# Edge encoding of a graph network: stacked fp32r parts in one product, features loaded for seven tiles at once

**Trace summary.** The page is one execution under the profiler, slowest core; times in us unless marked ns, Lnnn a source line. Parts: engine busy times, 40 slices in busy tenths (PEclk is TensorE's granted clock), DMA queues, the critical chain, the costliest instruction groups (busy, mean ns, idle before and its releaser), DMA issues. The chain is left out here.

```text
span 4112.1 us, 85427 instructions
## 1 busy us (share of the span) xinstructions
PE 3232.5 (79%) x20257; PEld 2744.8 (67%) x20257; DVE 3231.3 (79%) x12476; ACT 2083.2 (51%) x4904; POOL 2425.1 (59%) x2972
## 2 busy tenths in 40 slices
PE   2999999999588888599999739992006777677786
PEld 1999999999577777477777527771004666566675
DVE  4677787788677777477777789996668999888887
ACT  0344444444377777566555416664443666554444
POOL 1878888888366566366666213335771333477776
PEclk7999999999799999799999869996558999899999
DMA  1576665554334544355555228886775888767775
GB/s 57 101 121 122 124 123 123 123 123 123 122 142 180 180 180 180 118 149 147 147 146 147 75 78 251 253 254 194 224 218 176 266 267 262 240 209 224 223 234 175
DMA packets 567390, 699.01 MB, mean 170 GB/s; under 512 B 95498, under 2 KB 509478, under 8 KB 556908
## 3 DMA queue, kind: packets, MB, share of 16 engines
q1 hardware_dynamic: 431852, 519.22, 41.3%
q0 software_dynamic: 78592, 122.93, 14.4%
q10 hardware_dynamic: 56448, 51.41, 3.7%
HBM read 493.09 MB, written 257.72 MB: 183 GB/s over the span
## 5 line engine op out<-in xcount | busy, mean ns | idle before, releaser
L838 PE MATMUL bank<-mlp_x_high,w 128*128 128x256 f32 x1568 | 439.3, 280 | 0.0
L839 PE MATMUL bank<-mlp_x_low,w 128*128 128x256 f32 x1568 | 438.9, 280 | 0.0
L840 PE MATMUL bank<-mlp_x_high,w 128*128 128x256 f32 x1568 | 438.6, 280 | 0.0
L1270 PE MATMUL bank<-w_res,main_xT 128*128 128x256 f32 x1560 | 405.8, 391 | 0.0
L899 ACT CAST mlp_x_high<-bank 128x512 fp32r<-128x512 f32 x196 | 114.9, 586 | 573.0 <-PE bank L851 570.2
L1886 POOL TENSOR_TENSOR sc_res<-sc_rows,bl_all 128x256 f32<-128x256 f32 x196 | 151.0, 770 | 333.2 <-ACT sc_rows L659 333.2
L1707 POOL TENSOR_TENSOR gc_msg<-gc_h,score 128x256 f32<-128x256 f32 x196 | 121.4, 619 | 366.2 <-PE bank L1748 225.7
L2024 PE MATMUL bank<-w_gcn,gn_aggT 128*128 128x256 f32 x784 | 226.9, 414 | 112.1 <-DVE gn_y L2061 111.6
L1270 PEld LDWEIGHTS bank<-w_res,main_xT 128*128 128x128 f32 x1560 | 274.6, 196 | 48.1 <-issue 3.2
L838 PEld LDWEIGHTS bank<-mlp_x_high,w 128*128 128x128 f32 x1568 | 295.3, 188 | 0.0
L840 PEld LDWEIGHTS bank<-mlp_x_high,w 128*128 128x128 f32 x1568 | 294.7, 188 | 0.0
(11 more groups left out here) (455 smaller groups left out, 11884.8 us busy)
## 6 DMA issues: line engine op xcount, KB each, us to landing
main_xin<-x SPq DMA_DIRECT2D x39, 1280.0 KB
out<-main_y SPq DMA_DIRECT2D x39, 1280.0 KB
x_src<-mlp_xs SPq DMA_DIRECT2D x196, 128.0 KB
state<-mlp_rows SPq DMA_DIRECT2D x196, 128.0 KB
gs_xs<-x_src SPq DMA_DIRECT2D x196, 128.0 KB
h_src<-gs_h SPq DMA_DIRECT2D x196, 128.0 KB
gc_h<-h_src SPq DMA_DIRECT2D x196, 128.0 KB
gc_own<-state SPq DMA_DIRECT2D x196, 128.0 KB, 3.2
```

The costliest lines, as they stand in the source:

```text
L838: pe.matmul(out_ap, high, x_high[:, q, c, :], start=c == 0, stop=False)
L839: pe.matmul(out_ap, high, x_low[:, q, c, :], start=False, stop=False)
L840: ins = pe.matmul(out_ap, low, x_high[:, q, c, :], start=False, stop=c == 2 * FC - 1)
L1270: pe.matmul(to, xT[:, k.body_slot, w, c, :], m.w_res[:, c, :], start=c == 0, stop=False)
```

**Timings so far.**

| what | value |
|---|---|
| time, median of 3 | 4108.95 us (4107.95 to 4110.39) |
| profiled execution: its own time / its span in the trace | 4114.06 us / 4112.1 us |
| TensorE busy over the span | 3232.5 us (79%) |
| VectorE busy over the span | 3231.3 us (79%) |
| ScalarE busy over the span | 2083.2 us (51%) |
| GpSimd busy over the span | 2425.1 us (59%) |
| mean granted TensorE clock | 0.913 of full speed |

**Computes.**

```python
h = (x @ W.T).reshape(n, H, D)                       # H = 8, D = 32
h_src, h_dst = h[src], h[dst]
alpha = jnp.einsum('ehd,hd->eh', h_src, a_src) + jnp.einsum('ehd,hd->eh', h_dst, a_dst)
enc = jax.nn.relu(edge_attr @ edge_W.T + edge_b).reshape(-1, H, D)   # edge_attr: 25000 x 3
alpha = alpha + jnp.sum(enc * h_dst, axis=-1)
alpha = jnp.where(alpha >= 0, alpha, 0.2 * alpha)
# softmax over the edges of each destination, then the weighted sum of h_src
```

**Patch.** The weights and the features of the edge encoding are stacked three times on partitions 0 to 3, 32 to 35 and 64 to 67, the rest of the 68 rows being zero. A copy to fp32r rounds all of them; then rows 32 to 35 of the weights and rows 64 to 67 of the features are overwritten by the rests (value less rounded part). One fp32r product over 68 rows then sums rounded x rounded, rounded features x weights' rest, and features' rest x rounded weights. The features come for seven tiles at once, in three transfers into one of two buffers, instead of one transfer a tile; ScalarE rounds and VectorE subtracts once for each seven tiles. In the stage that prepares the weights, a memset comes ahead of all loads, four small loads and two VectorE instructions are added.

```diff
--- before.py
+++ after.py
@@ -46,6 +46,7 @@
 RING = 7
 UNROLL = 2 * RING
 LONG = 2 * UNROLL
+ENC_ROWS = 2 * 32 + EDGE_FEAT + 1
 TILES = -(-EDGES // (P * LONG)) * LONG
 EPAD = TILES * P
 BLOCKS = 2
@@ -222,14 +223,14 @@
     m.bias_mid, m.bias_gain = sb("bias_mid", [P, FEAT]), sb("bias_gain", [P, 2])
     m.w_src = sb("w_src", [P, FC, FEAT + HEADS])
     m.w_dst = sb("w_dst", [P, FC, FEAT + HEADS])
-    m.w_enc = sb("w_enc", [EDGE_FEAT + 1, FEAT])
+    m.w_enc = sb("w_enc", [ENC_ROWS, FEAT], F32R)
     m.wv = sb("wv", [P, FC, FEAT])
     m.w_gcn = sb("w_gcn", [P, FC, FEAT])
     m.w_res = sb("w_res", [P, FC, FEAT])
     rows = ("b2", "bias", "bv", "bl", "q_row", "k_row")
     m.b2, m.bias, m.bv, m.res_bias, m.q_row, m.k_row = (sb(n + "_all", [P, FEAT]) for n in rows)
     m.bias_mv, m.bias_var_eps, m.qk_bias = sb("bias_mv", [P, 2]), sb("bias_var_eps", [P, 1]), sb("qk_bias", [P, 1])
-    names = ["ident_done", "load_done", "dve_chain", "parts_done", "parts_in", "masked", "prod_done", "res_ready", "mean_done", "mid_ready", "row_done", "rank_zero"]
+    names = ["ident_done", "load_done", "dve_chain", "parts_done", "parts_in", "masked", "prod_done", "res_ready", "mean_done", "mid_ready", "row_done", "rank_zero", "enc_zero", "enc_high"]
     ctx, s = phase(nc, "weights", names)
     with (ctx, nc.Block() as block):
         def tmp(name, shape, dt=F32):
@@ -251,11 +252,13 @@
 
         def column(ap):
             return ap.rearrange("(c p) o -> p (c o)", p=P)
+        enc_raw = tmp("enc_raw", [ENC_ROWS, FEAT])
         loads = [
             (w1[:], chunks(d.L0_W1)), (w2[:], chunks(d.L0_W2)), (m.b2[:], d.L0_b2.partition_broadcast(P)), (m.b1[:], column(d.L0_b1.unsqueeze(1))),
             (m.w_src[:, :, 0:FEAT], chunks(d.L1_WT)), (m.w_dst[:, :, 0:FEAT], chunks(d.L1_WT)), (w_nat[:], chunks(d.L1_W)), (mask[:], chunks(d.head_mask)),
             (a_col[:, 0, :], column(d.L1_a_src)), (a_col[:, 1, :], column(d.L1_a_dst)),
-            (m.w_enc[0:EDGE_FEAT, :], d.L1_eWT), (m.w_enc[EDGE_FEAT:EDGE_FEAT + 1, :], d.L1_eb.unsqueeze(0)),
+            *((enc_raw[b:b + EDGE_FEAT, :], d.L1_eWT) for b in (0, 32, 64)),
+            *((enc_raw[b + EDGE_FEAT:b + EDGE_FEAT + 1, :], d.L1_eb.unsqueeze(0)) for b in (0, 32, 64)),
             (m.bias[:], d.L1_bias.partition_broadcast(P)), (bias_col[:], column(d.L1_bias.unsqueeze(1))),
             (m.wv[:], chunks(d.L2_Wv)), (wvT[:], chunks(d.L2_WvT)), (m.bv[:], d.L2_bv.partition_broadcast(P)),
             (qk_col[:, 0, :], column(d.L2_wq)), (qk_col[:, 1, :], column(d.L2_wk)),
@@ -266,6 +269,7 @@
 
         @block.sync
         def _(sp):
+            sp.wait_ge(s.enc_zero, 1)
             with nc.allow_non_contiguous_dma("columns of small vectors"):
                 for to, frm in loads:
                     sp.dma_start(to, frm).then_inc(s.load_done, 16)
@@ -280,6 +284,7 @@
 
         @block.gpsimd
         def _(pool):
+            pool.memset(enc_raw[:], 0.0).then_inc(s.enc_zero, 1)
             pool.memset(m.ident[:], 0.0).then_inc(s.ident_done, 1)
             pool.wait_ge(s.ident_done, 1)
             pool.affine_select(out=m.ident[:], in_=m.ident[:], compare_op=ALU.not_equal, fill=1.0,
@@ -333,6 +338,10 @@
 
             dve.tensor_copy(m.w1[:, 0], w1[:])
             link(dve.tensor_copy(m.w2[:, 0], w2[:]))
+            dve.tensor_copy(m.w_enc[:], enc_raw[:]).then_inc(s.enc_high, 1)
+            dve.wait_ge(s.enc_high, 1)
+            low = slice(32, 32 + EDGE_FEAT + 1)
+            dve.tensor_tensor(m.w_enc[low, :], enc_raw[low, :], m.w_enc[low, :].bitcast(F32), ALU.subtract)
             dve.tensor_tensor(m.w1[:, 1], w1[:], m.w1[:, 0].bitcast(F32), ALU.subtract)
             dve.tensor_tensor(m.w2[:, 1], w2[:], m.w2[:, 0].bitcast(F32), ALU.subtract)
             for k in range(2):
@@ -1343,14 +1352,15 @@
 
     names = ["bn_done", "seen", "root_done", "recip_done", "scal_done", "put_done", "x1_done", "tr_done", "evac_done",
              "prod_done", "enc_done", "h_done", "mul_done", "red_done", "score_done", "dve_chain", "aff_ask", "aff_root",
-             "flags_done", "ones_done", "enc_ready"]
-    rings = ["src_in", "dst_in", "edge_in", "h_out"]
-    ctx, s = phase(nc, "gat_scores", names, rings, [("x_in", UNROLL)])
+             "flags_done", "ones_done", "enc_ready", "edge_high", "edge_low"]
+    rings = ["src_in", "dst_in", "h_out"]
+    ctx, s = phase(nc, "gat_scores", names, rings, [("x_in", UNROLL), ("edge_in", 2)])
     with ctx:
         def sb(name, shape, dt=F32):
             return ctx.enter_context(nc.sbuf_tensor("gs_" + name, shape, dt))
         xs, xd = sb("xs", [P, UNROLL, FEAT]), sb("xd", [P, RING, FEAT])
-        edge = sb("edge", [EDGE_FEAT + 1, RING, P])
+        edge = sb("edge", [ENC_ROWS, 2, RING, P])
+        parts = sb("parts", [ENC_ROWS, 2, RING, P], F32R)
         stats, mom, junk = sb("stats", [P, 2, 6]), sb("mom", [P, RING, 3]), sb("junk", [P, 2, FEAT])
         root, rstd, scal = sb("root", [P, RING, 1]), sb("rstd", [P, RING, 1]), sb("scal", [P, RING, 2])
         x1, xT = sb("x1", [P, 2, FEAT]), sb("xT", [P, 2, 2 * FEAT])
@@ -1367,13 +1377,13 @@
                     if k := tile_at(g, u, 0):
                         hold(sp, s.x1_done, k.t - (UNROLL - 1))
                         sp.dma_start(xs[:, k.body_slot, :], tile_rows(m.x_src, k.t)).then_inc(s.x_in[k.body_slot], 16)
-                    if k := tile_at(g, u, 4):
-                        if isinstance(k.t, int) and k.t == 0:
+                    if (k := tile_at(g, u, 1)) and k.slot == 0:
+                        if k.t == 0:
                             sp.wait_ge(s.ones_done, 1)
-                        hold(sp, s.prod_done, k.t - (RING - 1))
-                        frm = d.edge_attr_T[:, k.t * P:k.t * P + P] if isinstance(k.t, int) else \
-                            d.edge_attr_T[:, bass.ds(k.t * P, P)]
-                        sp.dma_start(edge[0:EDGE_FEAT, k.slot, :], frm).then_inc(s.edge_in[k.slot], 16)
+                        hold(sp, s.edge_low, k.turn - 1)
+                        for b in (0, 32, 64):
+                            sp.dma_start(edge[b:b + EDGE_FEAT, k.half, :, :].rearrange("r i e -> r (i e)"),
+                                         d.edge_attr_T[:, k.t * P:(k.t + RING) * P]).then_inc(s.edge_in[k.half], 16)
                     if k := tile_at(g, u, 12):
                         hold(sp, s.h_done, k.t + 1)
                         sp.dma_start(tile_rows(m.h_src, k.t), h[:, k.slot, 0:FEAT]).then_inc(s.h_out[k.slot], 16)
@@ -1404,6 +1414,10 @@
                         wait(act, s.h_out[k.slot], 16 * k.turn)
                         wait(act, s.score_done, k.t - (RING - 1))
                         act.copy(h[:, k.slot, :], p_src[k.pair][:, 0:WIDE]).then_inc(s.h_done, 1)
+                    if (k := tile_at(g, u, 7)) and k.slot == 0:
+                        act.wait_ge(s.edge_in[k.half], 48 * (k.body + 1))
+                        wait(act, s.prod_done, k.t - RING)
+                        act.copy(parts[:, k.half, :, :], edge[:, k.half, :, :]).then_inc(s.edge_high, 1)
                     if k := tile_at(g, u, 9):
                         act.wait_ge(s.tr_done, k.t + 1)
                         wait(act, s.prod_done, k.t - 1)
@@ -1426,12 +1440,12 @@
                 def step(g, u):
                     if k := tile_at(g, u, 10):
                         pe.wait_ge(s.evac_done, k.t + 1)
-                        pe.wait_ge(s.edge_in[k.slot], 16 * (k.turn + 1))
+                        pe.wait_ge(s.edge_low, k.turn + 1)
                         wait(pe, s.h_done, k.t - 1)
                         wait(pe, s.mul_done, k.t - 1)
                         src = [xT[:, k.pair, c * P:(c + 1) * P] for c in range(FC)]
                         dst = [xT[:, k.pair, FEAT + c * P:FEAT + (c + 1) * P] for c in range(FC)]
-                        pe.matmul(p_enc[k.pair][:, 0:FEAT], edge[:, k.slot, :], m.w_enc[:], start=True, stop=True)
+                        pe.matmul(p_enc[k.pair][:, 0:FEAT], parts[:, k.half, k.slot, :], m.w_enc[:], start=True, stop=True)
                         for c in range(FC):
                             pe.matmul(p_src[k.pair][:, 0:WIDE], src[c], m.w_src[:, c, :], start=c == 0, stop=c == FC - 1)
                         for c in range(FC):
@@ -1495,6 +1509,10 @@
                         to = m.score[:, k.t, :] if isinstance(k.t, int) else \
                             m.score[:, bass.ds(k.t, 1), :].rearrange("p o h -> p (o h)")
                         dve.tensor_tensor(to, red[:, k.pair, :], both[:, k.pair, :], ALU.add).then_inc(s.score_done, 1)
+                    if (k := tile_at(g, u, 8)) and k.slot == 0:
+                        dve.wait_ge(s.edge_high, k.turn + 1)
+                        dve.tensor_tensor(parts[64:ENC_ROWS, k.half, :, :], edge[64:ENC_ROWS, k.half, :, :],
+                                          parts[64:ENC_ROWS, k.half, :, :].bitcast(F32), ALU.subtract).then_inc(s.edge_low, 1)
                     if k := tile_at(g, u, 11):
```

**Outcome.** The edit saved 1.8% of the run time.

The changed kernel takes 4036.29 us (median of 4, 4032.30 to 4037.59) against 4108.45 us (median of 4, 4105.15 to 4110.39) for the kernel before: ratio 0.9821, 95% interval 0.9808 to 0.9833. The profiled execution took 4037.59 us, its span is 4035.7 us, and its mean granted clock is 0.912.

What follows compares the result with a forecast made beforehand. The prediction took TensorE to bound the stage before, then GpSimd, with VectorE and TensorE close by. The stage gains 196 x (3.03 - 2.64) = 76 us, 3 us are given back: 4109 - 73 = 4036 us, range 4022 to 4062.

Steps and rivals of the forecast that it cites:

- TensorE sets the pace before: In the changed stage of the kernel before: TensorE busy for all of 100 us, 3.03 us a tile.
- TensorE would need 2.52 us after, from 0.63 us less one fp32r pass of 0.12 us: Edge encoding: one fp32r pass replaces two passes, so TensorE needs about 3.03 - 0.63 + 0.12 = 2.52 us a tile.
- GpSimd comes next, 2.61 us a tile: Changed stage: GpSimd issues a gather every 1.30 us, two cost 2.61 us a tile, so TensorE's gain can't be kept whole.
- VectorE at 2.49 us, with an estimated 1.2 us for the new subtraction: Changed stage: VectorE's 2.32 us a tile plus 0.17 us for a subtraction of 1.2 us in seven tiles.
- Lumps on VectorE and ScalarE (the new subtraction and copy, once in seven tiles) bring the tile to 2.64 us: Changed stage: work every seventh tile, three engines within 0.1 us, costs a little more than the floor: 2.64 us a tile.
- 3 us given back in the start: Longer memset in the stage, plus memset, loads and two VectorE instructions in the weights' stage: an estimated 3 us lost.
- The way to end slower: less clock for a TensorE that idles: Changed stage: TensorE granted less clock; at 0.78 a tile takes 3.23 us, the kernel about 4151 us; chance of slower 0.04.

**Why the prediction was right, and where its steps were off.**

The main cause, outright: the encoding's weights had only 4 rows, and their load, and that of the 128-row weights behind them, was not hidden behind the products beside them. With 68 rows it is, and TensorE, which had set the pace at 3.04 us a tile, comes down to 2.65 us in f32 and 2.34 us in fp32r, level with or below GpSimd, which needs 2.61 to 2.68 us for its two gathers. Padding the f32 encoding to 68 rows, with the rest of the stage unchanged, took 4039.01 us against 4109.81 us; the whole change took 4036.29 us against 4108.45 us. On top of that the fp32r product gives TensorE another 0.31 us a tile, which the kernel can't use. The fp32r pass gives most of the gain without the rows too: the changed kernel with its product over 4 rows took 4052.84 us.

Four variants of one product, TensorE's time for a tile:

| | 4 rows | 68 rows | rows are worth |
|---|---|---|---|
| f32, two passes | 3.04 us (4109.81 us the kernel) | 2.65 us (4039.01 us) | 0.39 us |
| fp32r, one pass | 2.72 us (4052.84 us) | 2.34 us (4036.29 us, TensorE not the limit) | 0.38 us |
| fp32r is worth | 0.32 us | 0.31 us | |

The two effects add up on TensorE (0.70 us), not in the kernel: either alone brings the tile to 2.72 us or less, and at about 2.66 us GpSimd takes over.

- **TensorE sets the pace before.** Right: busy for the whole stretch at 3.04 us a tile.
- **TensorE would need 2.52 us after, from 0.63 us less one fp32r pass of 0.12 us.** Mis-sized: a free tile takes 2.34 us. I put the whole 0.63 us down to two f32 passes, and missed that the idle time ahead of the weight loads meant a load that nothing hid. One pass for two is worth 0.32 us, not 0.51 us; the row count, which the forecast doesn't mention, is worth another 0.38 us, partly outside those 0.63 us: 0.14 us instead of 0.31 us lie between the pair of transposes and the encoding, and the four source passes take 0.89 us instead of 1.00 us. That the forecast lost nothing by it is luck: the stacked parts happened to fill 68 rows. The same fp32r pass over 4 rows left TensorE at 2.72 us, still the limit, and the kernel at 4052.84 us.
- **GpSimd comes next, 2.61 us a tile.** Right, and it is what put the forecast where the time came out. In 400 us of the changed stage its gathers and the 0.30 us ahead of each fill the time; with the destination gather left out, the kernel took 3997.52 us and the tile 2.48 us. That the time is met to 0.3 us is luck, as runs of one kernel spread over 5 us and more.
- **VectorE at 2.49 us, with an estimated 1.2 us for the new subtraction.** The subtraction was sized well (1.08 us). That VectorE stands at 2.49 us, within about 0.1 us of GpSimd (0.12 us by the forecast's own figures), no run shows: in the changed kernel VectorE is busy for 2.36 us a tile, and with the destination gather left out for 2.32 us. The 2.48 us a tile of that run are something else: TensorE's 2.34 us in six tiles and 3.34 us in the seventh.
- **Lumps on VectorE and ScalarE (the new subtraction and copy, once in seven tiles) bring the tile to 2.64 us.** Right in size (2.66 us), wrong in mechanism. In the changed kernel the lump does not delay tiles by itself; it holds up gathers. One that started 0.07 us after a subtraction took 1.89 us instead of 1.00 us. In 400 us, 31 gathers took 8.5 us more than 1.00 us each: six of them, with 4.1 us, started during a subtraction, the other 25 with or during an instruction of VectorE's statistics that both kernels have. Without the subtraction it was 3.0 us, and the tile 2.62 us; 5.5 us less over 151 tiles are those 0.04 us. (The kernel's time fell by 7 us too, by ratios whose intervals overlap.) Once the destination gather was left out, the lump did delay tiles by itself, by 1.00 us in every seventh. When a held gather comes free is visible: each of the 31 ended 0.86 to 0.88 us after the VectorE instruction with two operands in SBUF that ran when it started, whereas a gather that had started 0.06 us ahead of a subtraction took 1.00 us. What the two share, the runs do not show. The Trainium skill, "SBUF — State Buffer", "Who interferes with whom", says that a VectorE instruction with two inputs in SBUF contends with a GpSimd instruction that reads SBUF; the subtraction has two such inputs, and the trace agrees so far (1.89 us beside 1.00 us).
- **3 us given back in the start.** A little too small: the stage begins 1.8 us later, and its first encoding waits 3.0 us for the first subtraction, so that it starts 4.8 us later (1736.3 us against 1731.5 us).
- **The way to end slower: less clock for a TensorE that idles.** It didn't happen. At 90 to 92 us busy of 100 the granted clock stayed at 1.00 (2.4 GHz) from 1800 to 2240 us, and the mean of the span went from 0.913 to 0.912.
- **The load for seven tiles**, for which the forecast had no term: alone it gave 4111.76 us against 4109.81 us, ratio 1.0002 (0.9993 to 1.0012), nothing while TensorE is the limit.

What stays open: why a 4-row load isn't hidden. The Trainium skill, "TensorE: Matmul & The Clock Gate", "The mechanism", says that a weight load overlaps products in flight only when their row groups differ; it also lets a load go ahead that goes to a background weight buffer. These traces show loads of 128 rows beginning beside a product of 68 rows (2002.61 beside one from 2002.52 on) and beside one of 128 (in the kernel before 2004.52, beside the source product from 2003.74 on), whereas loads of 4 rows beside 128, and of 128 beside 4, waited; against the first rule the measurement decides, and which of these loads the second covers, no run shows. No row count between 4 and 68 was tried, so where the change of behaviour lies isn't known.

**What to carry to other kernels.**

Look at the weight loads beside a small contraction before changing its format: if their records begin together with their own product, after idle time that nothing explains, pad both operands, the weights with zeros (the features held ones here), and measure; here padding 4 rows to 68 gave 71 us for two changed shapes and one added memset. Price each engine's own floor, ring empty and nothing to wait for, before summing a gain: it bounded this one at 0.38 us of 0.70 us a tile. And work added to an engine that isn't the limit may slow the one that is, if the two get in each other's way, as VectorE's subtraction did with GpSimd's gathers. Last, a mean pace that agrees with one engine's sum is not yet that engine's: look at the single tiles. Here a mean of 2.48 us was 2.34 us six times and 3.34 us once.

**What was unexpected of the hardware.**

- A product over 4 rows cost TensorE 0.38 to 0.39 us a tile more than the same over 68 rows, in f32 and in fp32r alike, though the weight loads themselves take the same time (184 ns median for 4 rows, 192 ns for 68, both f32). The Trainium skill, "TensorE: Matmul & The Clock Gate", "Why this matters for your kernels", has a single product over 32 rows take the time of one over 128; in a stream with other shapes, these runs show, that doesn't carry over to 4 rows.
- A gather on GpSimd, 1.00 us by itself, took up to 1.91 us when VectorE's subtraction of 4 x 896 elements, 1.08 us, had started just before it. It is not slowed but held: whether it started 0.05 us or 0.61 us into the subtraction, it ended 0.87 to 0.88 us after the subtraction's end. A VectorE instruction of 0.41 us with both operands in SBUF did the same to 25 gathers (up to 1.29 us); one of 0.42 us with an operand in a bank of PSUM did not, in 56 cases.
